# Attention output projection from split full-row operands, mixing in 64-column tiles, last quarter through memory, four weight places

### What is the reference?

```python
ar = einsum('bhnd,bhmd->bhnm', qr, kr) + einsum('bhnd,bhmd->bhnm', qi, ki)
ai = einsum('bhnd,bhmd->bhnm', qi, kr) - einsum('bhnd,bhmd->bhnm', qr, ki)
w = softmax(sqrt(ar**2 + ai**2 + 1e-08) * HD**-0.5)
out_r, out_i = w @ vr, w @ vi                       # "mix", to (B, N, D)
attn_r = out_r @ Wo_r.T + bo_r                      # "attn", the projection
attn_i = out_i @ Wo_i.T + bo_i
R = einsum('bnd,ned->bne', attn_r, int_Wr) - einsum('bnd,ned->bne', attn_i, int_Wi)   # "inter"
I = einsum('bnd,ned->bne', attn_r, int_Wi) + einsum('bnd,ned->bne', attn_i, int_Wr)
# cosines of phase differences between streams, weighted by strength, sum over streams: "unit", "cosines", "super"
sup_r, sup_i = (both divided by their joint norm)   # "moments", "norm"
mr = sup_r @ Mr.T - sup_i @ Mi.T                    # "meas"
mi = sup_r @ Mi.T + sup_i @ Mr.T
out = gelu(layernorm(sqrt(mr**2 + mi**2) @ post_W.T + post_b))   # "post"
```

### What was edited?

Real and imaginary parts are no longer stacked in one tile. `mix` writes each head of a pair with its own 64-column matmul, so that a tile holds 128 full rows of one part. The projection contracts over 128 rows, with both operands split into a high part (rounded to the fast float32 format) and a low part (the difference), three products for each. ScalarE makes the high parts, VectorE the low part of quarter 0, GpSimd those of the others and of Wo. The last quarter's mixed values are written to memory and read back once quarter 1 is projected. `inter` has four weight places instead of five, R and I two buffers instead of three, and `moments` moves right behind `super`.

```diff
-WSLOTS = 5
+WSLOTS = 4
...
-    steps += [("score", C - 1), ("mix", 0), ("turn", C - 1), ("mix", 1), ("turn_back", C - 1), ("mix", 2), ("mix", 3)]
+    steps += [("score", C - 1), ("mix", 0), ("turn", C - 1), ("mix", 1), ("turn_back", C - 1), ("mix", 2), ("split", 0, 0), ("mix", 3)]
...
-    steps = []
+    steps = [("split", 0, 1)]
...
-            steps += [("supT", u - 1), ("form", bt - 1, 0), ("form", bt - 1, 1), ("moments", u - 2), ("moments", u - 1)]
+            steps += [("supT", u - 1), ("form", bt - 1, 0), ("form", bt - 1, 1)]
+        if bt < BT - 1:
+            steps += [("split", bt + 1, 0)]
         steps += [t[1], ("n2", u), ("unit", u)]
+        if bt < BT - 1:
+            steps += [("split", bt + 1, 1)]
         if bt:
             steps += [("norm", bt - 1)]
-        steps += [t[2], ("cosines", u), t[3], ("n2", u + 1), ("super", u), ("unit", u + 1)]
+        steps += [t[2], ("cosines", u), t[3], ("n2", u + 1), ("super", u), ("moments", u), ("unit", u + 1)]
         if bt < BT - 1:
-            steps += [("cosines", u + 1), ("super", u + 1)]
+            steps += [("cosines", u + 1), ("super", u + 1), ("moments", u + 1)]
...
-        MX = [R3[:, bt * 4096:(bt + 1) * 4096].rearrange("p (c x q) -> p c x q", c=C, x=2) for bt in range(BT)]
+        MX = [R3[:, bt * 4096:(bt + 1) * 4096].rearrange("p (c e q) -> p c e q", c=C, e=2) for bt in range(BT)]
+        homes = (0, 4096, 8192, 4096)
+        MXf = [R3[:, at:at + 4096].rearrange("p (c e q) -> p c e q", c=C, e=2) for at in homes]
+        MXlo = [R3s[:, at:at + 4096].rearrange("p (c e q) -> p c e q", c=C, e=2) for at in homes]
+        MXhi = R2s[:, 8192:12288].rearrange("p (c e q) -> p c e q", c=C, e=2)
+        Wohi = [z.rearrange("p (c f) -> p c f", c=C) for z in (rings[:, 0:2048], R2s[:, 0:2048])]
+        Wolo = [rings[:, 2048 * (r + 1):2048 * (r + 2)].rearrange("p (c f) -> p c f", c=C) for r in range(2)]
...
+        def split_chunks(bt, j):
+
+            return (slice(0, 2), slice(2, 4))[j] if bt else (slice(0, 3), slice(3, 4))[j]
...
@@ sync
+            for c in range(C):
+                for e in range(2):
+                    read_of(sp, ("mix", c, 1, 1, e))
+                sp.dma_start(md[:, 1024 * c:1024 * (c + 1)], MX[BT - 1][:, c].rearrange("p e q -> p (e q)")).then_inc(sem(f"last_out{c}"), 16)
...
+                if n == 2:
+                    last_out(sp)
+                if n == back_at:
+
+                    full(sp, ("attn", 1, KD - 1, 1))
+                    sp.dma_start(MXf[BT - 1].rearrange("p c e q -> p (c e q)"), md).then_inc(sem("in_last"), 16)
...
@@ tensor, mix
-                            for x in range(2):
-                                key = ("mix", c, h, gh, x)
+                            for e in range(2):
+
+                                key = ("mix", c, h, gh, e)
                                 begin(key)
                                 for g in range(4):
                                     gg = h * 8 + gh * 4 + g
-                                    mm = pe.matmul(bank(key)[:, g * P:(g + 1) * P], V[:, gg, (2 * c + x) * P:(2 * c + x + 1) * P],
-                                                   PR[c][h][:, gh * 4 + g, x * N:(x + 1) * N, :], start=True, stop=True)
+                                    for x in range(2):
+                                        at = e * 512 + (2 * c + x) * 64
+                                        mm = pe.matmul(bank(key)[64 * x:64 * x + 64, g * P:(g + 1) * P], V[:, gg, at:at + 64],
+                                                       PR[c][h][:, gh * 4 + g, x * N:(x + 1) * N, :], start=True, stop=True)
...
@@ tensor, attn
-                        for c in range(C):
-                            w = slot(("Wo", c // 2)).rearrange("p (c x f) -> p c x f", c=2, x=2)
-                            for x in range(2):
-                                for r in range(2):
-                                    rows_ = slice(r * 64, (r + 1) * 64)
-                                    mm = pe.matmul(bank(("attn", bt, et, r)), w[rows_, c % 2, x, et * P:(et + 1) * P], MX[bt][rows_, c, x, :],
-                                                   start=c == 0 and x == 0, stop=c == C - 1 and x == 1)
+                            key = ("attn", bt, et, r)
+                            begin(key)
+                            for c in range(C):
+                                mm = products(bank(key), [z[r][:, c, et * P:(et + 1) * P] for z in (Wohi, Wolo)],
+                                              [z[:, c, r, :] for z in (MXhi, MXlo[bt])], c == 0, c == C - 1)
+                            mm.then_inc(sem("tile_full"), 1)
...
@@ scalar
+                    if c in (0, 2):
+
+                        r = 1 - c // 2
...
+                        act.activation(Wohi[r], slot(("Wo", r)).rearrange("p (c f) -> p c f", c=C), ACT.Copy).then_inc(sem("wo_hi_ready"), 1)
+                if s == "split":
+                    bt, j = a
...
+                    cs = split_chunks(bt, j)
+                    act.activation(MXhi[:, cs], MXf[bt][:, cs], ACT.Copy).then_inc(sem("mx_hi_ready"), 1)
...
@@ vector
+                if s == "split" and a[0] == 0:
+                    cs = split_chunks(*a)
+                    dve.wait_ge(sem("mx_hi_ready"), a[1] + 1)
+                    dve.tensor_tensor(MXlo[0][:, cs], MXf[0][:, cs], MXhi[:, cs], ALU.subtract).then_inc(sem("mx_lo_ready"), 1)
...
@@ gpsimd
+                if s == "mix" and a[0] in (0, 2):
+
+                    r = 1 - a[0] // 2
+                    pool.wait_ge(sem("wo_hi_ready"), 2 - r)
+                    pool.tensor_tensor(Wolo[r], slot(("Wo", r)).rearrange("p (c f) -> p c f", c=C), Wohi[r], ALU.subtract).then_inc(sem("wo_lo_ready"), 1)
+                if s == "split" and a[0]:
+                    bt, j = a
+                    cs = split_chunks(bt, j)
+                    pool.wait_ge(sem("mx_hi_ready"), 2 * bt + j + 1)
+                    pool.tensor_tensor(MXlo[bt][:, cs], MXf[bt][:, cs], MXhi[:, cs], ALU.subtract).then_inc(sem("mx_lo_ready"), 1)
```

More of the change, by code:

```diff
@@ L127, in back @@
               ("super", u + 1), ("meas", 2), ("supT", u + 1), ("form", last, 1), ("amp", 0), ("evac", 2), ("square", 1), ("amp", 1),
-              ("meas", last), ("square", 2), ("amp", 2), ("moments", u), ("moments", u + 1), ("norm", last), ("evac", last), ("square", last)]
+              ("meas", last), ("square", 2), ("amp", 2), ("moments", u + 1), ("norm", last), ("evac", last), ("square", last)]
     steps += [("post", 0), ("pos", 0), ("amp", last), ("post", 1), ("pos", 1), ("norml", 0), ("out", 0), ("norml", 1), ("out", 1)]
@@ L203, in splits_in_order, with build @@
     return order + [("Wt", t, e, j) for t in range(2) for e in range(2) for j in range(2)]
-def build(nc, out, vd, zd, dwd, xT, w1, w2r, w2i, wk, wq, wv, b2, wo, wint, mr, mi, wp, cols, rows, ident, mask, strength):
+def build(nc, out, vd, zd, dwd, md, xT, w1, w2r, w2i, wk, wq, wv, b2, wo, wint, mr, mi, wp, cols, rows, ident, mask, strength):
     head, tail = front(), back()
@@ L227, in build @@
     FIRST_SUMS = 5
-    first_load = {(bt, i): wuse[(bt, *quarter(bt)[i], 0)][2] for bt in range(BT) for i in range(4)}
+    back_at = next(n for n, ld in enumerate(wloads) if ld[2] is not None and ld[2][0] == 1)
     common_at = {}
@@ L307, in build @@
         A = R1[:, 0:6144].rearrange("p (r k q) -> p r k q", r=3, k=KD)
[L308 to L316, removed]
+        U = R1[:, 6144:8192]
+        RIs = [R1[:, 8192 + 2048 * j:10240 + 2048 * j].rearrange("p (r n e) -> p r n e", r=2, n=N) for j in range(2)]
+        wp_ = [z.rearrange("p (n k e) -> p n k e", n=2, k=KD) for z in (R1[:, 12288:14336], R1[:, 14336:16384], R3[:, 12288:14336], R3[:, 14336:16384])]
+        parts = [R2[:, 2048:5120], R2[:, 5120:8192]]
+        X = [R3[:, 0:2048], R3[:, 2048:4096], R3[:, 8192:10240], R3[:, 10240:12288]]
+        prow = R3[:, 6144:7680].rearrange("p (j f) -> p j f", j=3)
+        Ms = [ring[:, 2048 * j:2048 * (j + 1)].rearrange("p (k o) -> p k o", k=KD) for j in (0, 1, 2)]
+        Wp = R3[:, 4096:6144].rearrange("p (k o) -> p k o", k=KD)
         bcol, at = {}, 0
@@ L414, in sup_of @@
         def sup_of(u):
-            return RIs[u % 3].rearrange("p r n e -> p (r n e)")[:, 0:2 * EC].rearrange("p (r e) -> p r e", r=2)
+            return RIs[u % 2].rearrange("p r n e -> p (r n e)")[:, 0:2 * EC].rearrange("p (r e) -> p r e", r=2)
+        def split_chunks(bt, j):
+            return (slice(0, 2), slice(2, 4))[j] if bt else (slice(0, 3), slice(3, 4))[j]
         def moments(u, k):
@@ L443, in values_out, with last_out @@
                 eng.wait_ge(sem(f"v_out{j}"), 16 * len(range(j, N * BT, STAGES)))
+        def last_out(eng):
+            for c in range(C):
+                eng.wait_ge(sem(f"last_out{c}"), 16)
         def sums_out(eng, n):
@@ L541, in _ @@
             full(sp, ("attn", BT - 1, KD - 1, 1))
-            sp.dma_start(Ms[2].rearrange("p k o -> p (k o)"), mr).then_inc(sem("in_m"), 16)
```

(66 more changed lines are left out.)

### What did one profiled run look like?

How to read it: one execution, slowest core, us unless ns; L and a number is a source line. 1 busy time by engine, 2 the same in 40 slices (tenths; PEclk the granted TensorE clock), 3 DMA queues, 4 the chain that set the end, 5 groups by cost and what they waited for, 6 DMA issues and landing times. The chain is left out here.

```text
span 732.2 us, 10154 instructions
## 1 busy us (share of the span) xinstructions
PE 686.2 (94%) x4280; PEld 534.5 (73%) x4280; DVE 418.1 (57%) x605; ACT 241.2 (33%) x345; POOL 130.6 (18%) x93
## 2 busy tenths in 40 slices
PE   6989999999999989988999999999989998999693
PEld 5768887878888877778946874687468746899571
DVE  4743352551123646594600298739873987398886
ACT  3561110211144746445311312431243124313323
POOL 1540050320257585606000000000000000000000
PEclk9999999999999999999999999999999999999897
DMA  7465246650033099960063610361047103810001
GB/s 259 146 252 196 99 172 230 199 241 20 1 115 117 36 265 220 230 173 2 9 280 104 241 58 1 123 222 58 0 170 333 57 1 119 316 82 1 1 1 58
DMA packets 19406, 95.34 MB, mean 130 GB/s; under 512 B 2320, under 2 KB 2576, under 8 KB 12832
## 3 DMA queue, kind: packets, MB, share of 16 engines
q1 hardware_dynamic: 16032, 82.61, 33.5%
q10 hardware_dynamic: 3328, 12.08, 4.1%
HBM read 74.74 MB, written 19.94 MB: 129 GB/s over the span
## 5 line engine op out<-in xcount | busy, mean ns | idle before, releaser
L555 PE MATMUL bank<-R_split 128*128 128x512 f32 x1008 | 232.4, 391 | 6.2 <-issue 3.3
L555 PEld LDWEIGHTS bank<-R_split 128*128 128x128 f32 x1008 | 188.2, 188 | 48.6 <-issue 9.6
L733 PE MATMUL bank<-R 128*128 128x256 f32 x768 | 168.6, 380 | 4.3 <-DVE R L1163 4.3
L733 PEld LDWEIGHTS bank<-R 128*128 128x128 f32 x768 | 144.7, 190 | 26.9 <-issue 6.2
L714 PE MATMUL bank<-R,ring 64*128 64x512 f32 x512 | 111.0, 591 | 0.0
L714 PEld LDWEIGHTS bank<-R,ring 64*128 64x128 f32 x512 | 49.2, 187 | 59.5 <-issue 59.4
L1301 POOL TENSOR_TENSOR R_split<-ring,R_split 128x1024 fp32r<-128x1024 f32 x17 | 43.5, 2580 | 121.8 <-ACT R_split L782 106.2
L1087 DVE COPY R<-bank 128x512 f32<-128x512 f32 x16 | 11.1, 692 | 62.0 <-PE bank L555 59.6
L927 ACT ACTIVATE R<-R,stc 128x256 f32<-128x256 f32 x32 | 16.6, 589 | 68.6 <-DVE R L1213 68.6
L904 ACT ACTIVATE sq<-bank 128x512 f32<-128x512 f32 x20 | 11.7, 587 | 76.3 <-PE bank L733 76.3
L1117 DVE TENSOR_REDUCE ring<-sq 128x16 f32<-128x256 f32 x32 | 13.5, 420 | 38.9 <-POOL sq L1317 38.9
(11 more groups left out here) (153 smaller groups left out, 789.6 us busy)
## 6 DMA issues: line engine op xcount, KB each, us to landing
R<-weight_sums SPq DMA_DIRECT2D x22, 1024.0 KB, 5.1
R<-in_wint SPq DMA_DIRECT2D x21, 1024.0 KB, 4.9
weight_sums<-R SPq DMA_DIRECT2D x20, 512.0 KB, 3.4
values<-R ACTq DMA_DIRECT2D x16, 512.0 KB, 2.6
R<-values SPq DMA_DIRECT2D x8, 1024.0 KB, 15.7
ring<-in_w2r SPq DMA_DIRECT2D x2, 1024.0 KB, 6.7
ring<-in_wv SPq DMA_DIRECT2D x2, 1024.0 KB, 7.5
ring<-in_w2i SPq DMA_DIRECT2D x2, 1024.0 KB, 7.4
```

What stands on the lines that cost most here:

```text
L555: mm = pe.matmul(dst, lhs[x], rhs[y], start=start and n == 0, stop=stop and n == 2)
L733: mm = pe.matmul(bank(key)[:, n * EC:(n + 1) * EC], A[:, q, k, at:at + P], wp_[place][:, n, k, :], start=k == 0 and n == 0, stop=k == KD - ...
```

### How long did it take before?

| | before |
|---|---|
| time, median of 3 runs | 736.37 us (733.97 to 736.85) |
| profiled execution | 734.02 us, span 732.2 us |
| TensorE busy | 686.2 us (94%) |
| VectorE, ScalarE, GpSimd busy | 418.1, 241.2, 130.6 us |
| mix, first to last matmul | 332.4 to 364.1 us |
| projection of quarter 0 | 364.26 to 392.0 us |
| projection of quarter 1 | 433.56 to 461.3 us |
| granted clock, 325 to 650 us / 650 to 732.2 us | 1.00 / 0.91 |

### What happened to the run time?

Slower: a run takes 3.0% more time than it did.

| | before | changed |
|---|---|---|
| time, median | 735.37 us (4 runs, 733.97 to 736.85) | 757.72 us (4 runs, 756.67 to 758.70) |
| ratio to before | | 1.030, 95% interval 1.027 to 1.033 |
| profiled execution | span 732.2 us | span 756.8 us |
| granted TensorE clock, mean | 0.99 | 0.96 |

The kernel is 3% slower, although TensorE has less to do. First the page of the changed kernel: span, busy times, the clock in 40 slices, and the group of GpSimd's new subtractions (busy us, mean ns, idle before).

The account below looks back on a forecast made before the run. In quarters 1 to 3 VectorE's chain, not TensorE, was taken to set the period. 736.4 + 3.8 (moments) + 1.0 (clock) - 0.7 (start) + 0.5 (GpSimd) = 741.0 us; predicted 741 us, range 734 to 751.

Parts of the forecast that it names:

- The projection's saving is worth nothing in quarters 1 to 3: Projection, quarters 1 to 3: TensorE only arrives earlier and waits for VectorE; none of those 16.8 us counted as gain.
- VectorE's chain: Quarter boundaries: drains wait behind VectorE's cosines, sums behind the previous quarter's last super; this sets the period, not TensorE.
- the way to a faster kernel that the prediction named: VectorE's chain shifts forward with TensorE's earlier tiles, two thirds of 22.4 us stay, about 722 us; faster by over 0.5%: 0.13.
- The moments: Quarters 1 to 3: two moments, 1.28 us, move from slack into VectorE's chain; 3.8 us added over three quarters.
- GpSimd against VectorE: GpSimd's new subtractions: they may slow VectorE a little; 0.5 us added.
- The start: Quarter 0: operands split first, projection starts near 369.2 instead of 364.3 us; of 5.6 us saved 0.7 is left.
- The clock elsewhere: TensorE's new waits of 3 to 5 us may lower its clock; 1 us added.
- Four weight places: Weight reloads with four places fall into TensorE's new slack; no time added.

### Why the prediction missed: right chain, its stalls mis-sized

**Main cause.** The change made the kernel 3.0% slower (757.7 against 735.4 us) because it shortens work that is not on the path and lengthens VectorE's work that is. The largest part is blocking between GpSimd and VectorE: GpSimd's subtraction that forms the second low part of a quarter runs while VectorE prepares the cosines, and VectorE's next operation with two inputs in on-chip memory waits until it ends. Three small bf16 operations take 5.28 us instead of 1.10, in each of three quarters, on the chain: 12.5 us. With that subtraction and the ScalarE copy it needs moved to where VectorE waits for TensorE, and nothing else changed, the kernel took 746.7 us, 11.0 us less, and the three operations took 1.09 us again.

**The projection's saving is worth nothing in quarters 1 to 3: right.** The prediction said that TensorE waits there for VectorE's chain, busy though it is (94%), and only arrives earlier. Each projection became 5.5 us shorter (22.2 instead of 27.7 us), and a wait of 8.7 to 10.3 us for ScalarE's drains stands behind it; the prediction had these waits at 3 to 5 us, as it had not counted how much longer the chain became. With half of the projection left out of the old kernel, 55 us of TensorE's work less, it ran only 13.7 us faster: one quarter's share. The reason lies in the order of steps: drains and sums of the next projection stand, on ScalarE and VectorE, behind `cosines` and `super` of the unit before, and start no earlier however early the matmuls end. So the way to a faster kernel that the prediction named, a chain that moves forward with TensorE's earlier tiles (about 722 us), did not show: even with the added work moved off the chain a quarter took 73.69 us, not less than the 73.43 us of before.

**The moments: right, and of the right size.** The prediction took 3.8 us for two moments a quarter moved into the chain. Moved out again, the spacing from one quarter's sums to the next fell from 74.96 to 73.69 us, 3.8 us for three. The timed difference was 5.3 us, of which 1.0 us (between the two traces) arose ahead of quarter 0's sums, where nothing had been moved.

**GpSimd against VectorE: the step that failed.** The prediction allowed 0.5 us, "may slow VectorE a little". It cost 12.5 us in the quarters and was part of the start's cost too. The runs showed no slight slowing but whole instructions waiting for one another: VectorE's bf16 operation at 432.44 us ended only after GpSimd's 436.78, and GpSimd's own instruction took 6.29 us instead of 4.52 because VectorE's was ahead of it. The Trainium skill, SBUF — State Buffer, section "Who interferes with whom", states this: a VectorE instruction with two SBUF inputs contends with a GpSimd instruction that reads SBUF, whoever issues first holds the shared ports for the whole instruction, and the other blocks. The trace agrees in both directions, with the numbers above. A VectorE operation that reads PSUM, at 345.07 us inside a GpSimd subtraction, kept its 0.28 us.

**The start: the term with the wrong sign.** The prediction had 0.7 us gained ahead of quarter 0's inter tiles: it let the projection start 4.9 us later, at 369.2 us, and take 5.6 us less. The inter tiles began 7.3 us later than before; the projection started at 374.8 us, 10.5 us later, and took only 3.2 us less. By the rows the 10.5 us are these:

- 0.9 us: mixing began later, which differs that much between executions.
- 2.1 us: VectorE's softmax ahead of the second half of mixing. Its operation of 0.29 us took 3.03, blocked by GpSimd's low part of Wo; ScalarE's copy of Wo in front of it cost little, as VectorE waited there 0.59 instead of 0.45 us.
- 1.4 us: the second half of mixing took 15.86 instead of 14.46 us, with a stretch at a granted clock of 0.53. With the same code it took 14.19 to 14.20 us in three other traces in which no such stretch fell into it.
- 6.1 us: TensorE stood with mixing done, while VectorE subtracted, drained and subtracted again. The prediction had this order, but the first subtraction was blocked as well (5.17 us instead of some 3.4).

The prediction had also not counted TensorE's lower clock behind that wait: the granted clock was 0.50 (1.2 GHz) for 5.5 us, and the first twelve products took 5.46 us, against 3.00 where the wait was gone. With quarter 0's low part left out, the changed kernel took 748.1 us, 9.6 us less; wait and slow products make 7.8 us of that. What the blocking by Wo's low parts alone costs here is read from rows and was not tried.

**The clock elsewhere: allowed 1 us, cost next to nothing.** TensorE's waits of 9 to 10 us in quarters 1 to 3 are also followed by some microseconds at a lower granted clock (0.50 from 552 to 556 us). But TensorE had done the tile ahead of the sums by the time these were ready: in quarter 2, its tile behind the sums ended 3.84 us after them in both kernels (547.46 - 543.62 and 566.02 - 562.18, worked out from the rows' starts and durations). The slow restarts in front of this wait cost nothing.

**Four weight places and the last quarter through memory: no cost seen.** TensorE waited 1.4 to 1.8 us for something else than an engine once in each of quarters 0 to 2, ahead of the last inter tile, which fewer places would explain; that was not tried. As TensorE isn't what these quarters wait for, its waits could cost little, and the pace with splits and moments moved was 73.69 us a quarter against 73.43 before.

**The sum.** Between the two profiled spans lie 24.6 us: 7.3 at the start, 16.9 in three quarters, 0.4 in the tail. Of the 16.9 us, blocking is 12.5 and the moments 3.8, and 0.6 us stay without a cause. With all three causes taken out (splits moved, moments moved, quarter 0's low part left out) the kernel took 733.4 us, 0.3% below the kernel before (735.9 us on the same chip): that, not 22 us, is what the faster projection is worth in this order of steps, and this even without the low part, which the correct kernel needs.

### What carries over to other kernels?

Before work is given to GpSimd, look at what VectorE does at that moment of the timeline: here their operations with two inputs in on-chip memory did not overlap, and the profile showed the blocked one as busy, with a duration far above its twins. Place such work where VectorE waits for another engine; here the same subtractions left the quarters' spacing within 1.5 us of the old one (74.96 against 73.43 us), and the moments were most of that. And ask of a faster stage which instruction picks up its result, and whether that one is in its queue behind something else: a 94% busy engine can still have slack at each boundary.

### What was not expected of the hardware?

- An operation of 128x128 elements on VectorE took 3.03 us instead of 0.29 us behind a GpSimd subtraction of 128x2048, and GpSimd's took 6.29 instead of 4.52 us behind VectorE's: the profile names no releaser for either.
- Mixing in 64-column tiles cost no TensorE time at the full clock: 128 of its instructions took 7.21 us, and 64 of the 128-column ones 7.38 us. The Trainium skill, TensorEngine Tiling (Array Packing), section "Key Properties", says that different tiles load and multiply in parallel; these rows agree.
- In the changed kernel's trace a stretch at half clock appeared inside mixing (granted clock 0.53 from 352.9 to 356.0 us, behind a wait of 1.57 us), which the kernel before has not, though it waits 1.22 us in one place of its mix. It doesn't belong to one place: with the splits and the moments moved, the same mixing code with the same wait of 1.57 us ran at 1.00 throughout (14.19 us for the second half), and without quarter 0's low part the stretch fell at 342 to 346 us, where TensorE had to wait for VectorE afterwards and nothing was lost. So up to 1.7 us at the start differ between executions. Why the clock falls there is left open.
